# Two VectorE operands and one set of window sums placed elsewhere in PSUM, in a two-layer graph network kernel

## The chip, the cores and the metric

The kernel runs on one core of a Trainium2 chip. The metric is device time in microseconds, from start to end of one execution. The kernel before takes 1634.37 us, the median of three runs (1633.8 to 1634.51).

## The reference

There are 50,000 nodes with 64 values each and 100,000 directed edges, sorted by destination; each node also has an edge to itself. Cut to what matters:

```
# layer 0
feat = [xn[dst], xn[src] - xn[dst]]          # xn: x normalised over the nodes
msg  = relu(feat @ W1 + b1) @ W2 + b2        # 128 hidden, 64 out
agg  = segment_max(msg, dst)
x    = layernorm(x + relu(agg))
# layer 1
agg  = segment_sum(x[src], dst)
out  = relu(x @ U.T + agg @ V.T)
x    = layernorm(x + out)
```

## The kernel before

The edges are cut into tiles of 128, four tiles to a group (a "step"), 196 groups. The two layers run one after the other. Both have the same outline: GpSimd fetches rows of 64 values by index with indirect DMAs (one DMA per tile of 128 rows), TensorE and VectorE reduce them to sums or maxima by destination, and the result goes to `agg`, a table in SBUF over all nodes. When a block of 1024 nodes has all its edges, a "node step" finishes it: residual sum, centring by a matmul, squares, root, scale, store. There are 49 node steps per layer. In each layer they start about half way, interleaved with the groups, one node step to two groups. All waits are written out by hand with semaphores. Each engine works its instructions in order.

**Layer 0.** GpSimd issues four indirect DMAs per group (L482). A group's buffer is free when TensorE has transposed the group four before. ScalarE marks the rows (L558), TensorE transposes (L1183) and does two matmuls (L1200, L1207), VectorE does two scans (L781, L808), builds a selection matrix `onehot` with a comparison (L752: one operand, `iota_p`, is in PSUM bank 4, the other, `rel_end`, in SBUF), and adds windows to `agg` (L749). In the node step ScalarE writes `act_t = relu(agg + b2)` (L618) and VectorE adds it to the rows of x: `res_t = xt + act_t` (L891, all three in SBUF).

**Layer 1.** Its gather needs 392 indirect DMAs (L510), into a ring of 32 tiles that ScalarE reads. ScalarE copies a group's four tiles into `xsxd` (L692, `stage1`). VectorE builds a selection matrix `hot1[g % 4]` (L1114 in `build_hot1`), comparing `iota1` with `rel`, both in SBUF. TensorE forms the group's window sums with 16 matmuls in the profile's count (L1221 in `windows`) into `ps_win[g % 4]`. VectorE adds them to `agg` (L749 in `add_window`, four adds). VectorE's step g first adds the sums of group g-2 with one add, builds the selection matrix of group g+2, and then does the other adds. In node stretches an even step also has `node_norm` (L901, L906) and at its end `node_sum` (L883, which reads `ps_uv` in PSUM and `in_t` in SBUF); an odd step has `node_squares` (L919) between its adds.

TensorE's order in a node stretch is: windows of the even group, windows of the odd group, then the node work: centring of one block (L1248, four products, 8 in the profile's count; it waits for `node_sum`), the two products U and V of the next block into `ps_uv` (L1260, L1261), and four transposes (L1270). The products U and V already wait until VectorE has done the second add of its odd step. `node_sum` of that block waits for them.

Before it writes group g's windows, TensorE waits (in its `step1`) until the bank is free. With four places the last user is group g-4, so it waits for `s_add1` to reach `(g - 3) * 4`, the adds of all groups up to g-4.

Of the kernel before, what the change touches and what calls it, by code (L numbers as in the profile page):

```python
# [46 lines left out]
P = 128  # L47
EPS = 1e-5

S = 4  # L50
GE = S * P
U = 4
# [6 lines left out]
DM = D * P  # L59
# [68 lines left out]
def gnn_kernel(nc, x, x_pairs, src_cols, dst_cols, dst_prev_cols, dst_next_cols, dst_rows, dst_prev_rows, dst_low,  # L128
# [6 lines left out]
    with ctx:  # L135
        def sb(name, shape, dt=F32):
            return ctx.enter_context(nc.sbuf_tensor(name, shape, dt))

        def sem(name):
            return ctx.enter_context(nc.semaphore(name))  # L140
# [47 lines left out]
        nodes = sb("nodes", [P, 9 * DM])  # L188
        xt = [nodes[:, i * DM:(i + 1) * DM] for i in range(2)]
        in_t = [nodes[:, i * DM:(i + 1) * DM] for i in range(2, 4)]  # L190
        act_t, res_t, sq = [nodes[:, i * DM:(i + 1) * DM] for i in range(4, 7)]
        res = [nodes[:, i * DM:(i + 1) * DM] for i in range(7, 9)]
        extra = [nodes[:, i * DM:(i + 1) * DM].rearrange("p (s c) -> p s c", s=S) for i in range(9)]
        extra += [sb(f"extra{i}", [P, S, 2 * C])[:, :, :] for i in range(9, EXTRA)]
# [25 lines left out]
        j_i = sb("j_i", [P, 4], I32)  # L220
        j_col = sb("j_col", [P, 4])
        ones = sb("ones", [P, P], BF16)
        iota1_sb = sb("iota1_sb", [P, P])
        iota1_i = sb("iota1_i", [P, P], I32)


        bank = [ctx.enter_context(nc.psum_tensor(f"bank{i}", [P, 512], F32)) for i in range(6)]
# [4 lines left out]
        ps_sel = [b[:, 0:S * MW].rearrange("p (s m) -> p s m", s=S) for b in bank[3:5]]  # L232
        iota_p = bank[4][:, 320:320 + 2 * MW]
        ps_in = bank[5]
        ps_cen = bank[6:8]
        ps_cols = bank[3]

        W1N = P // 2
        ps_win = [b[:, 0:S * W1N].rearrange("p (s m) -> p s m", s=S) for b in (bank[0], bank[1], bank[3], bank[4])]
        iota1 = iota1_sb[:, :]  # L240
        halves1 = pair[:, :].rearrange("p (h k) -> p h k", h=2)[:, :, 0:T // 2]
        ps_uv = bank[2]

# [46 lines left out]
        s_add1 = sem("windows1_added")  # L290
# [231 lines left out]
        def _(act):  # L522
# [159 lines left out]
            def stage1(g, u):  # L682
                _, slots = nc.values_load_multi_w_load_instructions(
                    slot_k[0:1, bass.ds(g * S, S)], engines=[mybir.EngineType.Activation],
                    min_val=0, max_val=(RING - 1) * C,
                    skip_runtime_bounds_check_because="a tile's place in the ring, masked to the ring's size")
                landed = act.value_load(ready_g[0:1, bass.ds(g, 1)], min_val=1, max_val=GROUPS1)
                if reused_stage(g):
                    act.wait_ge(s_sel1, g - U + 1)
                act.wait_ge(s_rows, landed)  # L690
                for s in range(S):
                    last = act.copy(xsxd[u][:, s * C:(s + 1) * C], xx_all[:, bass.ds(slots[s], C)])  # L692
                last.then_inc(s_stage1, 1)
# [26 lines left out]
        def _(dve):  # L720
# [17 lines left out]
            def window_starts(g, table=mb):  # L738
                _, starts = nc.values_load_multi_w_load_instructions(  # L739
                    table[0:1, bass.ds(g * S, S)], engines=[mybir.EngineType.DVE], min_val=0, max_val=N // 2 - 1,  # L740
                    skip_runtime_bounds_check_because="half of a node's number, from a table clamped at zero")
                return starts
# [428 lines left out]
        def _(pe):  # L1171
# [45 lines left out]
            def windows(rows, hot, ps, done, width=MW):  # L1217

                for s in range(S):
                    for r in range(2):  # L1220
                        last = pe.matmul(ps[r * C:(r + 1) * C, s, :], rows(s), hot[:, s, r * width:(r + 1) * width],  # L1221
                                         start=True, stop=True)
                last.then_inc(done, 1)
# [129 lines left out]
            def step1(g, u, it, reuse):  # L1353
                pe.wait_ge(s_stage1, g + 1)
                pe.wait_ge(s_hot1, g + 1)
                if reuse:

                    pe.wait_ge(s_add1, (g - U + 1) * S)
                windows(lambda s: xsxd[u][:, s * C:(s + 1) * C], hot1[u], ps_win[u], s_sel1, P // 2)

            def body1(it, nodes):
                for u in range(U):
                    step1(it * U + u, u, it, True)
                    if u % 2:
                        nodes(it - NODES1_FROM, u // 2 - 1)

            for g in range(U):
                step1(g, g, 0, False)
            with pe.Fori(1, NODES1_FROM) as it:
                body1(it, no_nodes)  # L1370

# [58 lines left out]
```

## Time and profile before

| | |
|---|---|
| median of the runs | 1634.37 us |
| profiled execution | 1634.07 us |
| its span, first to last instruction | 1631.2 us |
| mean granted TensorE clock | 0.894 of full speed |
| VectorE (DVE) busy | 1303.5 us, 80% |
| GpSimd (POOL) busy | 1176.7 us, 72% |
| TensorE (PE) busy | 1154.4 us, 71% |
| ScalarE (ACT) busy | 793.0 us, 49% |

The span has four stretches that matter here: layer 0 without node steps (to about 574 us), layer 0 with node steps (574 to 1055; its last gather starts at 1028), layer 1 without node steps (1064 to about 1345), and layer 1 with them (to the end). GpSimd's busy time is that of the indirect DMA instructions, which make the descriptors. Between two of them lie 0.30 us, which the profile calls "issue".

### The profile page before, as it was taken

Reading aid. Unit: us, or ns where it says so; the run is one execution under the profiler, and the core shown is the slowest. Engines: PE = TensorE matmul, PEld = TensorE weight load, DVE = VectorE, ACT = ScalarE, POOL = GpSimd, SP = SyncE. Lnnn points to the kernel's source line nnn. Section 1 sums busy time; section 2 is a strip of 40 time slices with the busy share of each in tenths; the row PEclk is TensorE's granted clock in tenths of the full one; section 3 lists DMA queues with packets and bytes.
Section 4 is the critical chain, followed back from the end, with each engine's and each line's share of the span. In section 5 each row is a group of like instructions: output and inputs, shape, how many; then the busy total and the mean of one; then the engine's idle time right before and its main releaser. Section 6 shows DMA issues by size and latency. Waiting matters only on the chain. (4 is left out here: it accounts for less than half of the span.)

```text
span 1631.2 us, 41236 instructions
## 1 busy us (share of the span) xinstructions
PE 1154.4 (71%) x9856; PEld 668.4 (41%) x9856; DVE 1303.5 (80%) x2907; ACT 793.0 (49%) x2510; POOL 1176.7 (72%) x1191
## 2 busy tenths in 40 slices
PE   0687777777878888888888888633444447777776
PEld 0343333333334444444444444423333335555554
DVE  7899888988887899999999999845555557878787
ACT  4664454444444566666666666422222224444443
POOL 7757777777777777777777777177777777777760
PEclk9999899999999999999999999955555559999999
DMA  9321122222222233333434333311111113444442
GB/s 376 99 76 49 46 52 53 51 52 52 52 52 50 69 91 100 100 102 102 103 102 101 99 102 102 85 43 25 24 25 24 25 31 105 116 115 115 115 111 84
DMA packets 157759, 133.52 MB, mean 82 GB/s; under 512 B 29792, under 2 KB 130592, under 8 KB 156928
## 3 DMA queue, kind: packets, MB, share of 16 engines
q1 hardware_dynamic: 118016, 92.43, 18.3%
q0 software_dynamic: 37632, 38.61, 11.9%
q10 hardware_dynamic: 2048, 1.81, 0.4%
q8 instruction: 19, 0.31, 0.1%
q14 instruction: 44, 0.36, 0.1%
HBM read 106.64 MB, written 26.09 MB: 81 GB/s over the span
## 5 line engine op out<-in xcount | busy, mean ns | idle before, releaser
L482 POOL DMA_INDIRECT xx<-in_x,idx x740 | 734.3, 992 | 237.2 <-issue 213.0
L510 POOL DMA_INDIRECT xx<-y_dram,src_packed x392 | 398.4, 1016 | 159.6 <-issue 93.9
L749 DVE TENSOR_TENSOR agg<-agg,bank 128x65 f32 (+1 forms) x1568 | 338.5, 216 | 212.1 <-PE bank L1221 84.3
L558 ACT ACTIVATE xx<-xx,first 128x64 f32<-128x64 f32 x740 | 196.8, 337 | 318.0 <-DMA xx<-in_x,idx 318.0
L781 DVE TENSOR_TENSOR_SCAN xsxd<-masks,xsxd,bank 64x512 f32<-64x512 bf16 x195 | 250.7, 1286 | 52.8 <-PE bank L1183 47.4
L692 ACT COPY xsxd<-xx 128x64 f32 x784 | 133.9, 241 | 296.7 <-POOLq L516 186.3
L808 DVE TENSOR_TENSOR_SCAN runmax<-masks,runmax,bank 64x512 f32<-64x512 bf16 x195 | 247.8, 1271 | 22.6 <-PE bank L1207 20.3
L1200 PE MATMUL bank<-xsxd,wh 128*128 128x512 f32 x392 | 229.4, 668 | 0.5 <-DVE cols L868 0.4
L1207 PE MATMUL bank<-hid,w 128*64 128x512 f32 x392 | 214.9, 631 | 16.6 <-ACT mrow L576 16.6
L1221 PEld LDWEIGHTS bank<-onehot,mrow 128*64 128x64 f32 x3136 | 118.3, 139 | 201.0 <-DVE agg L749 168.0
L1183 PE MATMUL bank<-ident,xx 128*128 128x128 f32 x740 | 122.9, 290 | 103.7 <-ACT xx L558 101.0
L1221 PE MATMUL bank<-onehot,mrow 128*64 128x65 f32 x3136 | 147.2, 230 | 46.8 <-DVE agg L749 43.3
L1248 PE MATMUL pair<-cmat,nodes 128*128 128x128 f32 x784 | 116.8, 294 | 72.8 <-DVE nodes L883 60.1
L569 ACT COPY xsxd<-bank 64x512 f32<-64x512 f32 x196 | 112.9, 576 | 94.4 <-PE bank L1183 94.3
L1221 PE MATMUL bank<-onehot,xsxd 128*64 128x64 f32 x1568 | 85.0, 276 | 89.4 <-ACT xsxd L692 74.8
L1221 PE MATMUL bank<-hot,xsxd 128*64 128x64 f32 x1568 | 84.2, 274 | 80.4 <-ACT xsxd L692 78.5
L752 DVE TENSOR_TENSOR onehot<-bank,rel_end 128x520 f32<-128x520 f32 x196 | 135.8, 693 | 0.0
L1248 PEld LDWEIGHTS pair<-cmat,nodes 128*128 128x128 f32 x784 | 98.0, 196 | 86.4 <-issue 63.9
L585 ACT ACTIVATE hid<-bank,b1f 128x512 f32<-128x512 f32 x196 | 131.1, 669 | 4.2 <-PE bank L1200 4.1
L1183 PEld LDWEIGHTS bank<-ident,xx 128*128 128x128 f32 x740 | 79.4, 143 | 129.7 <-ACT xx L558 84.3
L1221 PEld LDWEIGHTS bank<-onehot,xsxd 128*64 128x64 f32 x1568 | 72.3, 182 | 103.2 <-DVE agg L749 71.1
L1221 PEld LDWEIGHTS bank<-hot,xsxd 128*64 128x64 f32 x1568 | 71.5, 180 | 93.9 <-DVE agg L749 69.6
(148 smaller groups left out, 1263.0 us busy)
## 6 DMA issues: line engine op xcount, KB each, us to landing
masks<-mask_dram SPq DMA_DIRECT2D x392, 64.0 KB
nodes<-in_x_pairs SPq DMA_DIRECT2D x49, 256.0 KB
y_dram<-nodes SPq DMA_DIRECT2D x49, 256.0 KB, 2.4
nodes<-y_dram SPq DMA_DIRECT2D x49, 256.0 KB
out<-nodes SPq DMA_DIRECT2D x49, 256.0 KB
xx<-in_x,idx POOLq DMA_INDIRECT x740
agg<-in_x_pairs SPq DMA_DIRECT2D x5, 2048.0 KB, 23.7
xx<-y_dram,src_packed POOLq DMA_INDIRECT x392
```

The lines of the kernel that those rows point to most:

```text
L482: pool.indirect_dma_start(out=rows0(g, g % U)[:, s, 0:C], out_offset=None, in_=x, in_offset=bass.IndirectOffsetOnAxis(ap=idx[:, col:col + ...
L510: pool.indirect_dma_start(out=xx_all[:, at:at + C], out_offset=None, in_=y_rows, in_offset=bass.IndirectOffsetOnAxis(ap=idx1[:, 4 * g + s: ...
L558: last = act.activation(rows[:, s, C:2 * C], rows[:, s, 0:C], ACT.Copy, scale=first[:, bass.ds(g * S + s, 1)])
L749: dve.tensor_tensor(w, w, ps[:, s, :], ALU.add).then_inc(added, 1)
L752: dve.tensor_tensor(onehot[i][:, :, :], iota_p.unsqueeze(1).to_broadcast([P, S, 2 * MW]), table[:, bass.ds(g * S, S)].unsqueeze(2).to_broa ...
L781: dve.tensor_tensor_scan(xsxd[ua][C:P, :], masks[ua][C:P, :], ps_xt[C:P, :], start, ALU.mult, ALU.add).then_inc(s_xd, 1)
L808: dve.tensor_tensor_scan(runmax[i][0:C, :], masks[uc][0:C, :], ps_m[0:C, :], start, ALU.add, ALU.max).then_inc(s_ms, 1)
L1183: last = pe.transpose(ps_xt[:, s * P:(s + 1) * P], rows0(a, ua)[:, s, :], ident[:, :])
L1200: pe.matmul(ps_h[:, :], wh[:, :], xsxd[(u - 2) % U][:, :], start=True, stop=True).then_inc(s_h, 1)
L1207: pe.matmul(ps_m[0:C, :], w2[:, :], hid[i][:, :], start=True, stop=True).then_inc(s_m, 1)
L1221: last = pe.matmul(ps[r * C:(r + 1) * C, s, :], rows(s), hot[:, s, r * width:(r + 1) * width], start=True, stop=True)
L1248: last = pe.matmul(ps_cen[i][:, j * P:(j + 1) * P], res_t[:, j * P:(j + 1) * P], cmat[:, :], start=True, stop=True)
```

## The change

`act_t` moves from SBUF to PSUM bank 5, and `iota1` from an SBUF tile of its own to bank 3. Bank 3 held one of layer 1's four window sums. The four places are now three banks: groups 0 and 2 (modulo 4) use banks 0 and 4, and groups 1 and 3 share bank 1. For an odd group TensorE now waits for the adds up to group g-2; for an even one the wait is what it was.

```diff
-        act_t, res_t, sq = [nodes[:, i * DM:(i + 1) * DM] for i in range(4, 7)]
+        res_t, sq = [nodes[:, i * DM:(i + 1) * DM] for i in range(5, 7)]
...
-        iota1_sb = sb("iota1_sb", [P, P])
...
+        act_t = bank[5]
...
-        ps_win = [b[:, 0:S * W1N].rearrange("p (s m) -> p s m", s=S) for b in (bank[0], bank[1], bank[3], bank[4])]
-        iota1 = iota1_sb[:, :]
+        ps_win = [b[:, 0:S * W1N].rearrange("p (s m) -> p s m", s=S) for b in (bank[0], bank[1], bank[4], bank[1])]
+        iota1 = bank[3][:, 0:P]
...
-                    pe.wait_ge(s_add1, (g - U + 1) * S)
+                    pe.wait_ge(s_add1, (g - (1 if u % 2 else U - 1)) * S)
...
-                step1(g, g, 0, False)
+                step1(g, g, 0, g == U - 1)
```

## Rows read from the trace of the kernel before

**Rows 1.** Stretch; busy us (count) of PE, PEld, DVE, ACT, POOL; PEclk, DMA share, GB/s.
```profile
574.00:1031.00 457.00, 382.90 (x2828) 203.84 (x2828) 420.64 (x795) 289.39 (x795) 347.51 (x355) 1.00 0.39 101
1064.00:1335.00 271.00, 110.22 (x1572) 92.38 (x1574) 138.70 (x491) 67.70 (x396) 209.28 (x203) 0.50 0.12 26
1345.00:1600.00 255.00, 197.07 (x2109) 138.54 (x2108) 201.49 (x604) 119.11 (x489) 181.22 (x183) 0.98 0.41 112
```

**Rows 2.** The gathers' lines: duration ns min/median/max, first and last start us.
```profile
L482 POOL DMA_INDIRECT xx<-in_x,idx x740: 938/944/3053, 4.6 to 1028.2; - x185
L510 POOL DMA_INDIRECT xx<-y_dram,src_packed x392: 939/944/1445, 1064.2 to 1586.5; - x196
```

**Rows 3.** Waits from 700 to 1000 us: us in total, times, longest.
```profile
ACT xx L558 <- DMA xx<-in_x,idx: 109.6, 58, 3.2
```

**Rows 4.** Waits from 1200 to 1335 us.
```profile
ACT xsxd L692 <- POOLq L516: 80.6, 25, 3.3
```

**Rows 5.** Waits from 1400 to 1500 us.
```profile
PE pair L1248 <- DVE nodes L883: 23.4, 16, 1.7
...
ACT xsxd L692 <- POOLq L516: 1.6, 2, 0.8
```

**Rows 6.** Timeline, layer 1 without node steps: start us, us.
```profile
1303.80 0.69 DVE L1114 TENSOR_TENSOR hot<-iota_sb,rel 128x512 f32<-128x512 f32 x1
...
1303.98 1.33 POOL L510 DMA_INDIRECT xx<-y_dram,src_packed  x1 [0.30 <-issue]
```

**Rows 7.** Timeline, layer 0 with node steps.
```profile
708.52 0.66 DVE L891 TENSOR_TENSOR nodes<-nodes 128x512 f32<-128x512 f32 x1
708.65 1.35 POOL L482 DMA_INDIRECT xx<-in_x,idx  x1 [0.30 <-PE bank L1183]
```

**Rows 8.** Four VectorE lines: duration ns min/median/max, first and last start.
```profile
L752 DVE TENSOR_TENSOR onehot<-bank,rel_end x196: 691/693/700, 68.4 to 1049.7; 128x520 f32<-128x520 f32 x196
...
L1114 DVE TENSOR_TENSOR hot<-iota_sb,rel x98: 682/692/766, 1063.2 to 1609.6; 128x512 f32<-128x512 f32 x98
...
L891 DVE TENSOR_TENSOR nodes<-nodes x49: 656/658/691, 574.5 to 1055.2; 128x512 f32<-128x512 f32 x49
...
L883 DVE SCALAR_TENSOR_TENSOR nodes<-bank,nodes x49: 683/683/693, 1345.0 to 1623.0; 128x512 f32<-128x512 f32 x49
```

**Rows 9.** Timeline, layer 1 with node steps, two groups and one node step.
```profile
1473.36 1.15 PE L1221 MATMUL bank<-hot,xsxd 128*64 128x64 f32 x32
...
1474.87 0.68 DVE L883 SCALAR_TENSOR_TENSOR nodes<-bank,nodes 128x512 f32<-128x512 f32 x1
...
1475.68 1.15 PE L1248 MATMUL pair<-cmat,nodes 128*128 128x128 f32 x8 [1.17 <-DVE nodes L883]
...
1476.30 0.21 DVE L749 TENSOR_TENSOR agg<-agg,bank 128x64 f32 x1
...
1476.67 1.02 PE L1260 MATMUL bank<-nodes,bdu 128*128 128x512 f32 x2
...
1477.02 0.56 DVE L749 TENSOR_TENSOR agg<-agg,bank 128x64 f32 x2
...
1480.99 0.69 DVE L883 SCALAR_TENSOR_TENSOR nodes<-bank,nodes 128x512 f32<-128x512 f32 x1
...
1481.24 0.95 POOL L510 DMA_INDIRECT xx<-y_dram,src_packed  x1 [0.31 <-issue]
```

**Rows 10.** Timeline, an early node step in which the sum waited.
```profile
1347.98 1.16 PE L1248 MATMUL pair<-cmat,nodes 128*128 128x128 f32 x8
...
1350.96 0.69 DVE L883 SCALAR_TENSOR_TENSOR nodes<-bank,nodes 128x512 f32<-128x512 f32 x1 [1.65 <-PE bank L1261]
```

**Rows 11.** Timeline, first and last sum of the regular stretch.
```profile
1375.73 0.69 DVE L883 SCALAR_TENSOR_TENSOR nodes<-bank,nodes 128x512 f32<-128x512 f32 x1
...
1603.48 0.68 DVE L883 SCALAR_TENSOR_TENSOR nodes<-bank,nodes 128x512 f32<-128x512 f32 x1
```

**Rows 12.** Timeline, centring while the clock had dropped.
```profile
1411.64 1.87 PE L1248 MATMUL pair<-cmat,nodes 128*128 128x128 f32 x8 [1.73 <-DVE nodes L883]
```

## The prediction

> **What bounds the kernel now.** I read the busy times by stretch first, then the durations of GpSimd's gathers, then the waits, and last the timeline of one period in each stretch.
>
> In layer 0 with node steps, 355 gathers fill 457 us: 347.51 us busy [rows 1], and 355 gaps of 0.30 us make 106.5, together 454. GpSimd pauses only for issue. Downstream, ScalarE reaches a group's rows before they have landed: 58 waits of 1.9 us on the gather in 300 us, one per group [rows 3]. So GpSimd's rate is the rate of the stretch. In layer 1 without node steps it is the same: 203 gathers, 209.28 busy and 61 of gaps in 271 us [rows 1], and ScalarE waits 80.6 us of 135 for rows [rows 4].
>
> In layer 1 with node steps this turns. ScalarE waits 1.6 us in 100 for rows, while TensorE's centring waits for VectorE's sum 16 times, 23.4 us together [rows 5]. The period is from one sum (L883) to the next: 39 periods take 1603.48 - 1375.73 = 227.75 us, 5.84 each [rows 11]. Here VectorE's own sequence of two steps sets the pace, and a faster GpSimd gives nothing.
>
> **The change part by part.**
>
> *A gather is lengthened by one kind of VectorE instruction.* The median gather takes 0.944 us in both layers, the longest of layer 1 1.445 [rows 2]. The timeline shows when: a gather that starts 0.18 us after L1114 (two SBUF operands) takes 1.33 us [rows 6], one that starts 0.13 us after L891 (two SBUF operands) 1.35 [rows 7]. Both end 0.8 us after the VectorE instruction does, as if their own work had to wait for that end. A gather that starts 0.25 us into L883, which has one operand in PSUM, takes 0.95 [rows 9]. The change gives L1114 and L891 that form.
>
> The Trainium skill ("SBUF — State Buffer", Who interferes with whom) infers that `tensor_tensor` does not stall descriptor generation, as it takes only the shared pair's read interface. Here it does: 1.33 against 0.944 [rows 2, 6]. By that sentence the change would win nothing on GpSimd; this is the third rival.
>
> *Gain in layer 0.* Excess over 0.944: 347.51 - 355 x 0.944 = 12.4 us. The first half of layer 0 isn't touched (L891 starts at 574.5 [rows 8]). VectorE must keep up: it is busy 420.64 of 457 us [rows 1], so 36 us idle, of which I take 12 and add 49 x 0.025 us, as the sum with a PSUM operand should take L883's 0.683 instead of 0.658 [rows 8]. It fits, at 95% busy. Bounds: 6 (VectorE becomes late half the time) to 13.5. I take 12.4.
>
> *Gain in layer 1 before the node steps.* 209.28 - 203 x 0.944 = 17.6 us, and about 1.5 for the ten us to 1345 and for gathers cut by the edges of the window: 19. VectorE is busy half of the time there. L1114 itself stays: L752, with 520 elements and a PSUM operand, takes 693 ns, L1114 with 512 takes 692 [rows 8]. Bounds 16 to 20.
>
> The Trainium skill ("VectorE: DVE Perf Modes", The TRN2 errata) gives VectorE 58 fixed cycles for an SBUF source and 120 for a PSUM one, some 65 ns more per instruction. By that, as an estimate, 196 builds would cost 12.7 us of VectorE. The rows show 25 ns between L891 and L883 and nothing between L1114 and L752 [rows 8], so I leave it out.
>
> *Three banks.* Windows of an odd group g now wait for all four adds of group g-2. VectorE does these in its step g. Without node steps this costs nothing: an odd group's adds lie a whole gather period (two groups, 5 us) before the next odd windows. In the node stretch it closes a loop. Today TensorE does even and odd windows in one go at 1473.36, before the odd step begins at 1475.5, then waits for the sum and starts centring at 1475.68 [rows 9]. After the change: odd windows, centring, products U and V, sum, odd step with its last add, odd windows. Its length:
> - last add to the next TensorE start: 0.15 (second add ends 1476.51, L1260 starts 1476.67 [rows 9]);
> - odd windows, 16 of the 32 matmuls in 1.15: 0.58 [rows 9];
> - centring start to sum start where the sum really waited for the products: 1350.96 - 1347.98 = 2.98 [rows 10];
> - sum start to end of the odd step's last add: 1477.58 - 1474.87 = 2.71 [rows 9].
>
> Together 6.42 us against 5.84. Behind the waiting windows stand centring, the products, the transposes and the next even windows; the last two have slack, the products don't. The neighbours of each term allow 6.25 to 6.6 (registers for the next windows are loaded after the sum is issued, which may show 0.1). 39 periods x 0.58 = 22.6 us. The five intervals ahead of them took 1375.73 - 1345.0 = 30.7 and become about 33: +2. The last four took 1623.0 - 1603.48 = 19.5 [rows 8, 11]; three come into the loop at 6.3, the fourth stays near 4.4: +3.8. Three times in this stretch (one stands) the clock is at its lower level, half speed, for a few us and centring takes 1.87 instead of 1.15 [rows 12]. Now VectorE's sequence hides that; in the new loop about 0.9 each shows: +2.7. Sum +31, bounds +20 to +40.
>
> *Small parts.* ScalarE writes `act_t` (40 and 9 instructions of 0.71 us in the profile's grouping) to PSUM; it has slack in layer 0, zero. One copy of `iota1` into PSUM, once: zero, below 0.2 either way. Freed SBUF: nothing.
>
> *Sum.* 1634.07 - 12.4 - 19 + 31 = 1633.7 for the profiled execution; the median of the runs is 0.3 above it. The hot builds lose their share of the gathers' collisions in the other direction too (longest 766 against 692 [rows 8]), worth under 1 us. I say 1633. Gain and loss are as good as equal, each about 2% of the time.
>
> **The rivals.**
>
> 1. *The loop is much less than I think (faster).* Of two successive periods one has a VectorE pause before its even step and takes 6.12 (1474.87 to 1480.99 [rows 9]), the other 5.57. If TensorE's run-ahead absorbs most, only the short ones grow, to about 6.15: 20 x 0.55 = 11 us. Time 1634 - 31 + 11 = 1614. For it: the pause is real. Against it: the loop as added up is longer than 6.12 too. At its end, with no loss, 1603.
>
> 2. *The lower clock takes hold in the node stretch (slower).* TensorE now waits in every period for VectorE while nothing covers it. Without node steps in layer 1 it is busy 41% and the granted clock is 0.50; in the node stretch 77% and 0.98 [rows 1]. If it falls to 0.5 more often than three short times, the loop's TensorE part of 3.56 us grows by the ratio 1.87/1.15 to 5.8, 2.2 us per period. It decides from about two such periods more; ten give +22: 1655. Against it: TensorE stays busy 5.84/6.42 x 77% = 70%, nearer to the row at 0.98.
>
> 3. *The PSUM operand does not free GpSimd (the change doesn't do what it says).* Then the loss stands alone: 1634 + 31 = 1665. Against it: the gather inside L883 at 0.95 [rows 9].
>
> 4. *Layer 0 doesn't follow:* VectorE at 95% becomes the bound, gain 6 instead of 12.4: 1640.
>
> **How the numbers follow.** A measurement of this kernel tells 0.2% (3.3 us) from no change. My forecast, gain and loss of 25 to 40 us each that nearly cancel: 0.56, own range 1623 to 1643, of which 0.20 falls below 1631.1, 0.24 between, 0.12 above 1637.6. Rival 1: 0.16. Rival 2: 0.12. Rival 3: 0.06. Rival 4: 0.10 (0.03 of it inside 0.2%). Faster 0.36, same 0.28, slower 0.36 after rounding. The range for 8 in 10 takes in the near ends of rivals 1 and 2: 1613 to 1650.
>
> **What would show it.** Right: no gather of either node-free layer 1 or layer 0 after 574 us over 0.96 us, with GpSimd periods of 1.245; layer 1's first sum near 1345 - 31 = 1314; from there periods of 6.4 us, equal instead of alternating 5.57 and 6.12; TensorE's L1221 in runs of 16 with a wait for L749 ahead of the odd ones; L883 waiting for L1261. Wrong: gathers of 1.3 us still beside L1114; periods that still alternate (rival 1); a granted clock below 0.9 after the first sum (rival 2); waits of GpSimd for TensorE in layer 0 (rival 4).

## The result, and the profile after

The changed kernel takes 1650.35 us (1648.89 to 1652.48), against 1634.37; the ratio is 1.010, 95% interval 1.0077 to 1.0123. It is slower by about 16 us. The prediction said 1633, with a range up to 1650; both effects that it worked out are there, and a term that it put at 2.7 us measured 24. (One of the four executions of the kernel with four products in the pause, further down, took 1683.58 us at a granted clock of 0.736, a slower state, and is left out of its time.)

The three stretches of [rows 1], in the kernel after:

```profile
574.00:1031.00 457.00, 390.16 (x2910) 206.41 (x2911) 431.46 (x818) 297.36 (x814) 336.93 (x357) 1.00 0.40 102
1064.00:1335.00 271.00, 129.05 (x1748) 105.27 (x1745) 152.08 (x536) 76.62 (x438) 204.84 (x218) 0.53 0.14 31
...
1345.00:1600.00 255.00, 188.15 (x1786) 131.57 (x1786) 177.41 (x523) 102.11 (x412) 151.19 (x160) 0.92 0.37 98
```

Up to 1335 us everything got denser: 218 gathers in layer 1's first stretch where there were 203, in less busy time. In the node stretch everything got thinner: VectorE does 523 instructions where it did 604, and the granted clock is 0.92 instead of 0.98.

The gathers' lines and three of VectorE's [rows 2, 8] (duration ns min/median/max, first and last start), with what L883 waited for:

```profile
L482 POOL DMA_INDIRECT xx<-in_x,idx x740: 941/947/3056, 4.7 to 1018.5; - x185
...
L510 POOL DMA_INDIRECT xx<-y_dram,src_packed x392: 941/947/957, 1054.7 to 1596.5; - x196
...
L1114 DVE TENSOR_TENSOR hot<-bank,rel x98: 679/691/693, 1053.8 to 1624.4; 128x512 f32<-128x512 f32 x98
...
L891 DVE TENSOR_TENSOR nodes<-nodes,bank x49: 652/653/689, 577.4 to 1045.8; 128x512 f32<-128x512 f32 x49
...
L883 DVE SCALAR_TENSOR_TENSOR nodes<-bank,nodes x49: 690/691/693, 1317.4 to 1642.3; 128x512 f32<-128x512 f32 x49
...
  PE bank L1261: 38.6, 42
```

Read the maximum of L510: 957 ns, where it was 1445. No gather of layer 1 is lengthened any more. Counted over both layers after 574 us, 117 gathers took more than 0.96 us before and none does now. Before, all 30 that started during an L891 were among them, and 75 of the 93 that started during an L1114. Of the gathers ahead of 574 us, which the change does not touch, 50 were over 0.96 us and 52 are (the maximum of L482 is one of them). The first node sum of layer 1 starts at 1317.4 instead of 1345.0: 27.6 us won. The last one starts at 1642.3 instead of 1623.0. Between first and last lie 324.9 us instead of 278.0: 46.9 us lost. What follows the last sum is the same (8.2 us), so the span grows by 46.9 - 27.6 = 19.3 us, and that is 1650.5 - 1631.2.

Two periods of the node stretch, as the timeline has them (start us, us):

```profile
1402.13 0.69 PE L1221 MATMUL bank<-hot,xsxd 128*64 128x64 f32 x16 [1.75 <-DVE agg L749]
...
1402.75 1.16 PE L1248 MATMUL pair<-cmat,nodes 128*128 128x128 f32 x8
...
1403.74 1.02 PE L1260 MATMUL bank<-nodes,bdu 128*128 128x512 f32 x2
...
1404.61 1.02 PE L1261 MATMUL bank<-agg,bdv 128*128 x2
...
1405.66 0.69 DVE L883 SCALAR_TENSOR_TENSOR nodes<-bank,nodes 128x512 f32<-128x512 f32 x1 [0.17 <-PE bank L1261]
...
1407.83 0.56 DVE L749 TENSOR_TENSOR agg<-agg,bank 128x64 f32 x2
...
1408.44 1.04 PE L1221 MATMUL bank<-onehot,xsxd 128*64 128x64 f32 x16 [1.76 <-DVE agg L749]
...
1409.41 2.08 PE L1248 MATMUL pair<-cmat,nodes 128*128 128x128 f32 x8
...
1411.28 1.38 PE L1260 MATMUL bank<-nodes,bdu 128*128 128x512 f32 x2
...
1412.49 1.02 PE L1261 MATMUL bank<-agg,bdv 128*128 x2
...
1413.56 0.69 DVE L883 SCALAR_TENSOR_TENSOR nodes<-bank,nodes 128x512 f32<-128x512 f32 x1 [1.64 <-PE bank L1261]
```

This is the loop: odd windows (x16, alone now, after a wait for L749), centring, products, sum, last add of the odd step, odd windows. From 1402.13 to 1408.44 it takes 6.31 us. The next round is a slow one: the granted clock is at its lower level from 1408.6 to 1412.0, centring takes 2.08 us instead of 1.16, and the sum waits 1.64 us and starts 7.90 after the one before. Of the 48 intervals between sums, 15 are of this kind (7.89 to 7.98 us) and nearly all others 6.3. The granted clock drops 15 times between the first sum and the last, for 3.41 us each time. Before, centring was slow three times in the stretch, and VectorE's own sequence hid it.

### The profile page after: what moved, and what is told of

Same layout as the page of the kernel before. It is cut to its first block and busy times, and to the rows that moved or that the text cites. A ratio compares the mean times of both kernels' runs of the same rounds, so it can differ in the third digit from the quotient of the medians.

```text
span 1650.5 us, 41236 instructions
## 1 busy us (share of the span) xinstructions
PE 1181.7 (72%) x9856; PEld 686.0 (42%) x9856; DVE 1306.1 (79%) x2907; ACT 794.9 (48%) x2510; POOL 1138.8 (69%) x1191
## 3 DMA queue, kind: packets, MB, share of 16 engines
q0 software_dynamic: 37632, 38.61, 12.4%
## 5 line engine op out<-in xcount | busy, mean ns | idle before, releaser
L482 POOL DMA_INDIRECT xx<-in_x,idx x740 | 723.9, 978 | 237.6 <-issue 209.5
L510 POOL DMA_INDIRECT xx<-y_dram,src_packed x392 | 370.7, 946 | 207.2 <-issue 96.8
L749 DVE TENSOR_TENSOR agg<-agg,bank 128x65 f32 (+1 forms) x1568 | 337.8, 215 | 198.6 <-PE bank L1221 87.8
L1221 PEld LDWEIGHTS bank<-onehot,mrow 128*64 128x64 f32 x3136 | 117.6, 140 | 217.0 <-DVE agg L749 184.1
L1221 PE MATMUL bank<-onehot,mrow 128*64 128x65 f32 x3136 | 144.4, 231 | 56.7 <-DVE agg L749 53.1
L1221 PE MATMUL bank<-onehot,xsxd 128*64 128x64 f32 x1568 | 91.5, 280 | 120.2 <-ACT xsxd L692 63.2
L1221 PE MATMUL bank<-hot,xsxd 128*64 128x64 f32 x1568 | 89.2, 276 | 111.7 <-DVE agg L749 63.3
L1248 PE MATMUL pair<-cmat,nodes 128*128 128x128 f32 x784 | 127.9, 313 | 13.1 <-DVE nodes L906 10.0
L1221 PEld LDWEIGHTS bank<-onehot,xsxd 128*64 128x64 f32 x1568 | 75.4, 185 | 136.9 <-DVE agg L749 99.2
L1221 PEld LDWEIGHTS bank<-hot,xsxd 128*64 128x64 f32 x1568 | 73.5, 181 | 128.1 <-DVE agg L749 100.2
L1248 PEld LDWEIGHTS pair<-cmat,nodes 128*128 128x128 f32 x784 | 107.6, 213 | 24.3 <-DVE nodes L906 8.1
```

Of the source, the lines that this page charges most:

```text
L482: pool.indirect_dma_start(out=rows0(g, g % U)[:, s, 0:C], out_offset=None, in_=x, in_offset=bass.IndirectOffsetOnAxis(ap=idx[:, col:col + ...
L510: pool.indirect_dma_start(out=xx_all[:, at:at + C], out_offset=None, in_=y_rows, in_offset=bass.IndirectOffsetOnAxis(ap=idx1[:, 4 * g + s: ...
L749: dve.tensor_tensor(w, w, ps[:, s, :], ALU.add).then_inc(added, 1)
L1248: last = pe.matmul(ps_cen[i][:, j * P:(j + 1) * P], res_t[:, j * P:(j + 1) * P], cmat[:, :], start=True, stop=True)
```

## The experiments

**Is it the bank sharing, and all of it?** The three banks alone, with both operands left in SBUF:

```diff
-  (bank[0], bank[1], bank[3], bank[4])
+  (bank[0], bank[1], bank[4], bank[1])
...
-                    pe.wait_ge(s_add1, (g - U + 1) * S)
+                    pe.wait_ge(s_add1, (g - (1 if u % 2 else U - 1)) * S)
...
-                step1(g, g, 0, False)
+                step1(g, g, 0, g == U - 1)
```

> The kernel before with the three banks alone: groups 1 and 3 share bank 1, TensorE waits for the adds of group g-2 ahead of odd windows; act_t and iota1 stay in SBUF. Theory (bank sharing closes a TensorE-VectorE loop in the node stretch of layer 1, 6.30 us a period, and about 15 periods meet a drop of the clock at 1.6 us each): slower by what layer 1's node stretch lost in the changed kernel, 47 us, time 1681, gathers beside L1114 still at 1.3 us, and the first sum of layer 1 at 1345 as before. Rival (the PSUM operands themselves slow VectorE's steps in the node stretch): under 1650, with periods of 5.8 us.

Measured: 1680.92 us against 1634.45, ratio 1.0295 (1.0267 to 1.0323).

```profile
1345.00:1600.00 255.00, 188.85 (x1797) 132.14 (x1795) 176.79 (x520) 101.99 (x414) 163.58 (x167) 0.92 0.36 96
...
L883 DVE SCALAR_TENSOR_TENSOR nodes<-bank,nodes x49: 691/691/693, 1345.1 to 1670.4; 128x512 f32<-128x512 f32 x49
...
L510 POOL DMA_INDIRECT xx<-y_dram,src_packed x392: 938/944/1454, 1063.9 to 1626.7; - x196
...
PE bank L1221 <- DVE agg L749: 26.4, 15, 1.8
```

The first sum is at 1345.1, as before; from there to the last 325.3 us, as in the changed kernel (324.9). The loss of the node stretch belongs to the shared bank alone. The last row is the wait that makes it: TensorE's odd windows for VectorE's adds, 15 times in 100 us. The clock of the stretch is 0.92 here too, with 15 long intervals.

**What are the long periods?** The same kernel with constant products (their result is unused, so no output changes) into the free bank 3, ahead of the wait for the adds, so that TensorE works through part of its pause. First four of them:

```diff
                 for u in range(U):
+                    if u % 2 and nodes is nodes1:
+                        for _ in range(4):
+                            pe.matmul(bank[3][:, 0:P], cmat[:, :], ident[:, :], start=True, stop=True)
                     step1(it * U + u, u, it, True)
```

> As the run with the three banks alone, and TensorE has four constant products (128 columns each, result unused, into the free bank 3) ahead of its wait for the adds in every odd group of the node stretch; they last about 1.15 us and the pause there is 1.75. Theory (the clock drops come with TensorE's pause in every period, and the drops make the long periods of 7.9 us): fewer than 5 drops, nearly all periods at 6.30, time 1681 - 20 = 1661 or a little above. Rival (the long periods come from something else in the loop, or the drops from heat or chance): 12 or more long periods remain, time 1681 or more.

Measured: 1657.27 us, the median of three executions, ratio 1.0144 (1.0115 to 1.0172). More work, 24 us less time.

```profile
1345.00:1600.00 255.00, 227.40 (x2265) 166.88 (x2264) 190.18 (x560) 110.09 (x448) 171.72 (x177) 1.00 0.38 103
...
L883 DVE SCALAR_TENSOR_TENSOR nodes<-bank,nodes x49: 684/692/693, 1345.8 to 1647.3; 128x512 f32<-128x512 f32 x49
...
1404.16 1.16 PE L1365 MATMUL bank<-ident,cmat 128*128 128x128 f32 x8
1405.99 0.69 PE L1221 MATMUL bank<-onehot,xsxd 128*64 128x64 f32 x16 [0.68 <-DVE agg L749]
```

The clock of the stretch is 1.00. From first to last sum it takes 301.5 us instead of 325.3, with 42 periods of 6.3 and none of 7.9; the one interval of 7.0 is at the start. The loop itself is unchanged, only its pause is filled (0.68 us left of 1.76). So the long periods are clock drops: 15 of them make 325.3 - 301.5 = 24 us, 1.6 each.

**How much work in the pause does it take?** Two products, and one. Both ran in a comparison in which the kernel before took 1636.38 us:

> The odd groups sharing bank 1, all operands in SBUF, with two constant products instead of four ahead of TensorE's wait (about 0.58 us of a pause of 1.75). Theory (the drops depend on how long TensorE pauses in a period): 2 to 10 long periods, time 1662 to 1675, between the run without products (15 long, 1681) and the one with four (1 long, 1658). Rival (any work inside the pause is enough, or the products help in another way than by the clock): 1658 again with no drop, or 15 long periods with a time under 1675.

Measured: 1660.53 us, 24.2 above the kernel before, ratio 1.0147 (1.013 to 1.0164).

```profile
1403.83 0.69 PE L1221 MATMUL bank<-hot,xsxd 128*64 128x64 f32 x16 [1.12 <-DVE agg L749]
```

> The same with one constant product (about 0.3 us). Theory: 8 to 15 long periods, time 1670 to 1681. In every run of this family the time is 1657 plus 1.6 us for each period in which the clock drops.

Measured: 1661.6 us, 25.2 above the kernel before, ratio 1.0163 (1.0144 to 1.0181). In the node stretch of the kernel with one product:

```profile
1345.00:1600.00 255.00, 200.35 (x1998) 139.92 (x1997) 188.07 (x555) 109.06 (x446) 169.45 (x176) 0.99 0.39 103
...
1401.94 0.69 PE L1221 MATMUL bank<-hot,xsxd 128*64 128x64 f32 x16 [1.34 <-DVE agg L749]
...
1408.25 0.69 PE L1221 MATMUL bank<-onehot,xsxd 128*64 128x64 f32 x16 [1.35 <-DVE agg L749]
```

Each of the two has two long intervals (7.91 and 8.05 us; 7.42 and 9.24 us), all among the first three, and one clock drop between the first sum and the last, also at the start (3.4 us long with two products, 6.8 us with one). In the regular stretch behind them neither has a drop. I had expected steps in between, and there are none: without products the kernel is 46.5 us above the kernel before, with four 22.8. The first product, which takes 0.41 us off the pause, already brings 21 of these 24 us. The expectation for one product missed in count and time; that for two met the count and missed the time by 1.5 us. The theory that the drops go away when the pause is filled stands, but not as a slope.

**Is it any sharing, or this one?** Three banks with the even groups on bank 0 and odd groups each with one of their own:

```diff
-  (bank[0], bank[1], bank[3], bank[4])
+  (bank[0], bank[1], bank[0], bank[4])
...
-                    pe.wait_ge(s_add1, (g - U + 1) * S)
+                    pe.wait_ge(s_add1, (g - (U - 1 if u % 2 else 1)) * S)
...
-                step1(g, g, 0, False)
+                step1(g, g, 0, g == U - 2)
```

> The kernel before with three banks, but the even groups share one (banks 0, 1, 0, 4), and TensorE waits for the adds of g-2 ahead of even windows. Theory: VectorE's adds of its even step come before its sum, and TensorE has to wait for that sum anyway before it centres, so the wait for the adds ends earlier than one that is there already; periods stay at 5.84, time 1634 to 1638. Rival (any sharing of a bank by groups two apart costs a loop): 1660 or more.

Measured: 1633.19 us, ratio 0.9992 (0.998 to 1.0004).

```profile
1345.00:1600.00 255.00, 194.25 (x2093) 135.56 (x2093) 200.63 (x601) 115.76 (x485) 181.76 (x184) 0.99 0.42 112
...
L883 DVE SCALAR_TENSOR_TENSOR nodes<-bank,nodes x49: 683/684/693, 1347.4 to 1624.4; 128x512 f32<-128x512 f32 x49
```

No loss: 277.0 us from first to last sum, against 278.0 before. So three banks cost nothing by themselves, and sharing by groups two apart need not either; what costs is the wait ahead of the odd windows.

**Both gains without the loss.** The changed kernel with the even groups on one bank:

> The changed kernel with the even groups sharing bank 0 in place of the odd ones sharing bank 1. Theory: both gains stay (27 us up to the first sum of layer 1) and the node stretch keeps its periods of 5.84: time 1606, with 3 or 4 clock drops. Rival (a PSUM operand in the node stretch costs by itself): 1620 or more.

Measured: 1600.8 us (1600.02 to 1600.89), ratio 0.9796 (0.9776 to 0.9817): 2% faster than the kernel before, 3% faster than the changed one.

```profile
1345.00:1600.00 255.00, 187.46 (x2004) 130.85 (x2002) 199.03 (x598) 111.15 (x455) 148.15 (x157) 0.99 0.40 109
...
L510 POOL DMA_INDIRECT xx<-y_dram,src_packed x392: 938/944/953, 1051.7 to 1553.9; - x196
...
L883 DVE SCALAR_TENSOR_TENSOR nodes<-bank,nodes x49: 683/684/692, 1314.1 to 1590.3; 128x512 f32<-128x512 f32 x49
...
1401.90 0.69 DVE L883 SCALAR_TENSOR_TENSOR nodes<-bank,nodes 128x512 f32<-128x512 f32 x1
...
1401.98 1.15 PE L1221 MATMUL bank<-onehot,xsxd 128*64 128x64 f32 x32 [1.65 <-DVE agg L749]
...
1403.07 1.16 PE L1248 MATMUL pair<-cmat,nodes 128*128 128x128 f32 x8
...
1407.60 1.15 PE L1221 MATMUL bank<-hot,xsxd 128*64 128x64 f32 x32 [1.22 <-DVE agg L749]
```

The time is 5 us under the expectation: the first sum comes at 1314.1, 3.3 us earlier than in the changed kernel, and the node stretch is 1.8 us shorter than before.

TensorE waits for VectorE's adds here too, once in every period, as in the changed kernel. But the wait ends at 1401.98, when the sum of the even step has just begun. Both windows are done at 1403.07, half a microsecond after that sum, and centring begins that much later than it could. The products have slack for it: 276.2 us from first to last sum. A wait of nearly the same length is free in one place of the period and costs 47 us in all in the other. (The expectation for the run with the even groups sharing and no PSUM operands said that this wait ends before TensorE's wait for the sum. It does, by 0.6 us; but the windows behind it still end after the sum, and slack covers that.)

**The two gains one by one.** `act_t` in bank 5 and nothing else:

> The kernel before with act_t in PSUM bank 5 and nothing else. Theory (each L891 with two SBUF operands lengthens one or two gathers in layer 0's node stretch, by 12 to 13 us in all, and GpSimd sets the pace there): first gather of layer 1 about 12 us earlier, time 1622 to 1624. Rival (VectorE, 95% busy, becomes the bound there): gathers at 0.944 but pauses of GpSimd for TensorE, time 1628.

Measured: 1623.63 us against 1636.38 of the kernel before on the same chip, 12.8 us less, ratio 0.9919 (0.9903 to 0.9936). The stretch of layer 0 with node steps:

```profile
574.00:1031.00 457.00, 393.15 (x2925) 207.34 (x2924) 431.82 (x820) 297.38 (x815) 336.06 (x357) 0.99 0.41 102
```

336.06 us for 357 gathers is 0.941 each, against 0.979 in [rows 1]. No gather that starts during the sum `res_t` is over 0.96 us in this run, where all 30 were before; beside the builds of layer 1 they still are. Then `iota1` in bank 3 with the even groups on bank 0, `act_t` left in SBUF:

> The kernel before with iota1 in PSUM bank 3 and the even groups sharing bank 0; act_t stays in SBUF. Theory: the excess of the gathers beside L1114 up to the first node sum, 19 to 21 us, goes to the end of the chain: time 1613 to 1615, and with the run for act_t alone it adds up to the 33 us that both gave together. Rival (part of the gain is shared between the two): the two gains add up to more or less than 33 by over 4.

Measured: 1617.28 us, 19.1 us less, ratio 0.9883 (0.9865 to 0.9901); the time expected was missed by 2 us, as the kernel before ran 2 us longer in this comparison. (The gather of layer 1 is L509 in this kernel.)

```profile
L509 POOL DMA_INDIRECT xx<-y_dram,src_packed x392: 940/944/953, 1066.0 to 1570.0; - x196
```

12.8 + 19.1 = 31.9, against 33.6 for both together: they add up.

## Why the prediction was right or wrong

The sum of the prediction, term by term, in the profiled executions:

| term | predicted | measured |
|---|---|---|
| gathers freed in layer 0 | -12.4 | -12.3 from the first L891 to the last; -12.8 alone |
| gathers freed in layer 1 before the node steps | -19 | -18.1 (first gather to first sum: 262.7 for 280.8); -19.1 alone |
| the loop, 39 regular periods | +22.6 (0.58 each) | +18.0 (6.30 - 5.84 = 0.46 each) |
| the ends of the node stretch | +5.8 | +9.4, of which slow clock in 3 intervals about 4.2 (against the same intervals with four products in the pause) |
| slow clock in the regular periods | +2.7 | +19.6 (12 slow periods at 1.63) |

*Right: the first part.* Gathers beside L1114 and L891 were lengthened when both operands were in SBUF; with one in PSUM the longest in layer 1 is 957 ns, and the run with `act_t` alone and the run with `iota1` alone each gave what the excess in [rows 1] had said. The section Who interferes with whom of "SBUF — State Buffer" in the Trainium skill infers that `tensor_tensor` does not stall descriptor generation, and says of the same form, two inputs in SBUF, that it contends with GpSimd's reads. By the inference nothing would have been won; these runs disagree with it, by 12.8 and 19.1 us. What it is in the gather's instruction that waits for VectorE, a read or something else, no run here shows. Of the 27.6 us won to the first sum instead of 31, most of the rest is layer 0 before the stretch touched: L891 starts first at 577.4 instead of 574.5, and in the other kernels between 575.0 and 578.9 whatever they change.

*Right in kind, a little too large: the loop.* The measured period is 6.30, not 6.42. The wait after the last add is 0.05 us rather than 0.15 (the adds end at 1408.39), and centring to sum 2.91 rather than 2.98. The 0.15 was read from a row that shows no wait: L1260 at 1476.67 followed right behind centring. The signature came as written down: even periods, L1221 in runs of 16 with a wait for L749, L883 waiting for L1261. The runs with only the shared bank and with the other parity show that it is a loop, and no cost of three banks as such.

*Wrong: the term for the slow clock.* The step that failed is "Three times in this stretch (one stands) the clock is at its lower level ... in the new loop about 0.9 each shows: +2.7". Two things were wrong in it. The count was carried over from the trace of before, though the change lengthens TensorE's pause in the period: it is 1.17 and 1.73 us by turns before and 1.76 each time after. There are 15 slow periods instead of 3. And each costs 1.6 us, not 0.9. In the round from 1408.44, against the one before it, centring loses 0.88 us, which is the 0.9 of the prediction, and the odd windows and the U product, which are on the loop as well, lose 0.35 and 0.34 more. Together 24 us instead of 2.7. The span grew by 19.3 us where the prediction's terms add up to nothing: 21 us more for the clock, 4 us less won before the first sum, and 5 us less lost by the loop and the ends.

Rival 2 was this very mechanism, with a chance of 0.12 and 1655 us for ten periods at 2.2 us; there were 15 at 1.6. Its sign, a granted clock below 0.9 after the first sum, would have missed it: the clock is 0.92. What I set against it, "TensorE stays busy 5.84/6.42 x 77% = 70%, nearer to the row at 0.98", took the clock to follow the share of busy time evenly between two rows. The 39 regular periods of the changed kernel, and of the version at 1600.8 us:

```profile
1352.00:1617.30 265.30, 196.75 (x1874) 137.52 (x1873) 185.43 (x546) 106.78 (x429) 145.72 (x155) 0.92 0.36 96
...
1343.50:1570.80 227.30, 171.44 (x1872) 120.33 (x1872) 181.83 (x548) 103.21 (x429) 149.10 (x158) 1.00 0.42 113
```

TensorE is busy 74% of the first and 75% of the second (the slow periods swell the first; in a period at full clock it is 72%, 1.76 us idle of 6.30), and the clock is 0.92 against 1.00. So the drops did not come in proportion. The profiled executions of all kernels, by the pause in the regular periods: 1.76 us each time, 15 drops between the first sum and the last (the changed kernel and the one with the three banks alone); 1.73 and 1.17 by turns, 3 drops before and 1 with `act_t` alone; 1.65 and 1.22 by turns, 1 drop; 1.35 or 1.12 each time, 1; 0.68, none. Where there is one, it lies at the start. That filling the pause takes the drops away is shown. But a longer pause and a smaller share of busy time come together in these kernels, so the runs do not show which of the two it goes with, and how exactly the chip decides is not shown either.

*Wrong: the small costs of the operands.* L891 was to take 0.025 us more with a PSUM operand and takes 0.005 less (653 ns); ScalarE's L618, put at zero, is 35 ns shorter with its output in PSUM (675 ns for 710). Neither is on the path.

*Rivals 1, 3 and 4* fell: the long periods of before do not absorb the loop, the gathers are freed, and VectorE keeps up in layer 0 at 94% busy.

## What to carry to other kernels

When the engine that issues indirect DMAs sets the pace, look at which VectorE instruction is running where one of its DMAs takes longer than the median; moving one of two SBUF operands to PSUM can free it. When buffers get fewer, ask for each group what the engine does behind the new wait: if that work feeds the engine which releases the buffer, a loop is closed, and giving the spare buffer to the other parity may cost nothing. And when a change puts a pause into every period of TensorE, do not carry the number of clock drops over from the trace of before; count them as a cost of the new loop, at half speed for all of the loop that TensorE holds. How many there will be could not be told from the trace of before; a run with a few unused products in the pause shows what they cost.

## What the runs showed of the hardware

One product of 128 columns (0.4 us) in a pause of 1.76 us of TensorE, repeated every 6.3 us, took the number of long intervals from 15 to 2, the clock drops from 15 to 1, and the loss against the kernel before from 46.5 to 25.2 us. Useless work on an idle TensorE made the kernel 21 us faster, and three more products only 2 us more. A sharp effect of that kind I had not expected.
